# The last three chunks of a mixing stage written as one stretch: router of the last but one chunk beside the last recurrence

## Chip, cores and metric

The kernel runs on one core of a Trainium2 chip. The metric is device time in microseconds (us), the median of three runs. The kernel has an attention stage (about the first half of the span), a mixing stage (to about 1645 us) and an expert stage. Only the end of the mixing stage is touched.

## The reference, cut to what matters

After the attention layer x has 32 x 256 tokens of 128 values. Three residual layers follow, and all of them pass through the code that is changed:

```python
x = x + layernorm(ffn(layernorm(x)))            # silu/gelu, 128-512-512-512-128, ternary weights
# recurrence over the 256 tokens of each of the 32 sequences
xi = einsum('btd,hd->bth', layernorm(x), Wi) + bi
h_new = tanh(xt + h @ Wh.T + bh)                # step by step in t
x = x + layernorm(hs)
# router, shared expert and 32 routed experts
xn = layernorm(x)
logits = xn @ gate_w                            # 32 columns
topk_ids, topk_val = argmax(logits), max(logits)
xs = xn * sigmoid(topk_val)
shared = (silu(xn @ shared_gate) * (xn @ shared_up)) @ shared_down
routed = expert[topk_ids](xs)                   # ragged products over tokens sorted by expert
x = x + layernorm(shared + routed)
```

## The kernel before, in words

The mixing stage (function `mixing_experts`) cuts the 8192 tokens into NC = 16 chunks of 512 tokens. A chunk holds 16 time steps (STEPS) of the 32 sequences, as four groups (CT) of 128 rows. Each engine has a program of its own with semaphores between them; each runs its instructions strictly in the order in which they are written. A function `rounds` calls `step(p, a, c, v, h, q, z, par)` on every engine: in round k chunk p = k loads, a = k-1 and c = k-2 are in the feed-forward layers, v = k-3 does its output norm and the recurrence, h = k-4 its state norm, q = k-5 router and shared expert, z = k-6 its scatter. Five rounds (k = 16 to 20) stand behind the loop. In the last three c is None, and each engine's `step` has a branch for them (TensorE, for example, calls router_turn at L1265 and following), which handles chunks 13, 14 and 15.

The parts of a round that matter here, with their engines and lines:

- *sums, residual, recurrence_norm* (VectorE, L1640 to L1650): the output of the feed-forward layer in PSUM bank `yp` is scaled, normed and added; xn3 is the normed input of the recurrence. The norm factor is computed on GpSimd (`rstd`, L1148 and L1150), here and for every norm below. A norm's statistics are L1607 and L1611, its use L1616.
- *recurrence* (v): TensorE turns xn3 (L1214) and multiplies it into bank `xi` (L1301). Then 16 steps follow, each a small product (L1221) and a tanh on ScalarE (L1477), each waiting for the other. TensorE turns the states back (`state_turn`, L1320) and ScalarE copies them to `hs` (L1524).
- *state_stats, third_sum, third_norm* (VectorE, chunk h): statistics of hs, the norm, the sum with x2 into `row_buf` (L1763), statistics of that, and xn4, the router's input. third_sum writes a row_buf that the scatter of two chunks earlier must have left (semaphores placed0, placed1).
- *router* (q): turn xn4 (L1214), copy (L1506), `logits` into bank `route` (L1284); `choose` on VectorE (L1671 to L1682) takes the maximum and the one-hot row; `gate` is a tanh on ScalarE (L1519), `gated` scales the row (L1688 to L1698); `ranks` (L1308 to L1313) counts on TensorE, again into `route`; `place` (L1716 to L1742) is 21 small dependent VectorE instructions which give the address of every token in the sorted order, `pos_i`. Chunk q+1's place needs chunk q's. Logits of the next chunk wait for `pos`, since they overwrite `route`.
- *shared expert* (q): `shared(0)` and `shared(1)`, each a gate and an up product of 512 columns (L1271), a tanh (L1493) and two VectorE products (L1631, L1635); `shared_down` (L1292) and the copy to row_buf (L1514).
- *scatter* (GpSimd, L1159): four indirect DMAs a chunk write the rows to `sorted_d` in HBM.

In round 18, chunk 15's recurrence runs beside the router of chunk 13; in round 19 the router of chunk 14 starts, behind the recurrence's last step; in round 20 the router of chunk 15. On TensorE in round 18 the recurrence steps stand between the parts: step 0 after the input product, one step after each product of shared(1), one after ranks, one after each quarter of shared_down, then the rest.

SyncE loads the expert weights once the last output of the feed-forward layer is there (p_y, at the start of round 18), waits for all scatters (placed0 and placed1) and then loads sorted rows for the expert stage (L1103). That stage reuses the banks `yp`, `turn`, `xi`, `route` and main.

Of the kernel before, what the change touches and what calls it, by code (L numbers as in the profile page):

```python
# [910 lines left out]
def mixing_experts(nc, early, x1_d, mix, wgu, row_buf, sorted_d, gate_up, down, sh_gate_up, sh_down, out):  # L911
# [6 lines left out]
    with ExitStack() as ctx:  # L918
# [109 lines left out]
        def rounds(eng, step):  # L1028
# [8 lines left out]
            for k in range(NC, NC + 5):  # L1037
                step(*row(k, k % 2))

# [36 lines left out]
        def _(sp):  # L1076
            def gate_up_weights(e):
                sp.dma_start(wgu[:, e:e + 8, :], gate_up[e:e + 8].rearrange("e d i -> d e i")).then_inc(s["wgu"], 16)

            def step(p, a, c, v, h, q, z, par):  # L1080
                if v is not None:
                    wait(sp, s["x2"], v)
                    sp.dma_start(x1v[:], chunk_of(x1_rows, v)).then_inc(s["xv"], 16)
# [8 lines left out]
                if isinstance(v, int) and v == NC - 1:  # L1092
                    sp.wait_ge(s["p_y"], NC)
                    gate_up_weights(E // 2)
                    gate_up_weights(E // 2 + 8)
                    for e in range(0, E, 8):
                        sp.dma_start(wd[:, e:e + 8], down[e:e + 8].rearrange("e (c p) d -> p e c d", p=P))\
                          .then_inc(s["wd"], 16)

            rounds(sp, step)  # L1100
# [19 lines left out]
        def _(pool):  # L1120
# [42 lines left out]
            def step(p, a, c, v, h, q, z, par):  # L1163
# [6 lines left out]
                if c is None and z is not None:  # L1170
                    if v is not None:
                        scatter(z, 1 - par, 0, CT)
                    if h is not None:
                        rstd("h", h)
                        rstd("e", h)
                    scatter(q, par, 0, CT)
                    return
# [10 lines left out]
            rounds(pool, step)  # L1188
# [22 lines left out]
        def _(pe):  # L1211
# [14 lines left out]
            def step(p, a, c, v, h, q, z, par):  # L1226
                slots = iter(range(STEPS))

                def rnn(n=1):
                    if v is not None:  # L1230
                        for _ in range(n):
                            t = next(slots, None)
                            if t is not None:
                                rnn_step(v, t)

# [26 lines left out]
                def shared(m):  # L1262

                    if m == 0:
                        wait(pe, s["h1"], HC * (min(q + 4, NC) if isinstance(q, int) else q + 4))  # L1265
                    wait(pe, s["shid"], IC * q + m)
                    if isinstance(q, int) and q == 0 and m == 0:
                        pe.wait_ge(s["wsh"], 32)
                    for k, (bank, done) in enumerate(((main[2], "p_sg"), (main[3], "p_su"))):
                        o = k * I + m * P  # L1270
                        pe.matmul(bank[:, :], sgu[:, o:o + P], xn4T[:], start=True, stop=True).then_inc(s[done], 1)  # L1271
                        if c is None and m == 1:
                            rnn()

                def router_turn():
# [3 lines left out]

                def logits():  # L1280
                    wait(pe, s["pos"], q)
                    wait(pe, s["xn4T"], q + 1)
                    for k in range(CT):
                        m_ = pe.matmul(route[:, k * E:(k + 1) * E], xn4T[:, k * P:(k + 1) * P], gate_sb[:],  # L1284
                                       start=True, stop=True)
                    m_.then_inc(s["p_logit"], 1)

                def shared_down():
                    wait(pe, s["shid"], IC * (q + 1))
                    for k in range(CT):  # L1290
                        for m in range(IC):
                            m_ = pe.matmul(main[2][:, k * P:(k + 1) * P], shid[:, m, k * P:(k + 1) * P], sd[:, m, :],  # L1292
                                           start=(m == 0), stop=(m == IC - 1))
                        if c is None and k < CT - 1:
                            rnn()
# [49 lines left out]
                if q is not None:  # L1345
                    router_turn()
# [612 lines left out]
```

## Time and profile before

| what | value |
|---|---|
| median of three runs | 1876.61 us (1874.46 to 1876.85) |
| profiled execution | 1876.14 us, span 1874.4 us |
| TensorE matmul busy | 1692.9 us (90%) |
| VectorE busy | 1332.6 us (71%) |
| GpSimd busy | 998.3 us (53%) |
| ScalarE busy | 885.9 us (47%) |
| TensorE clock granted, mean | 0.966 of 2.4 GHz |
| the drain (rounds 18 to 20) | 1572.6 us (sums of chunk 15) to 1644.65 us (last pos_i) |
| first transposition of the expert stage | 1654.60 us |

Times in the rows are microseconds from the span's start. The page cuts the span into 40 slices; slice 35 (1593 to 1640 us) has a TensorE share of seven tenths where the slices of the mixing stage before it have nine, and the lowest granted clock behind the attention stage, 6 of 10. In a timeline a row gives start and length, engine, line, output tile and input tiles, and in brackets how long the engine was idle before and who released it. A TensorE row of fp32 operands counts two passes for each product, so a gate product with its up product is x4.

### The profile page before, as it was taken

What the parts mean: (1) busy time and instruction counts of PE and PEld (TensorE: products, weight loads), DVE (VectorE), ACT (ScalarE), POOL (GpSimd) and SP (SyncE); (2) the same over time, 40 slices, a digit from 0 to 9 for tenths busy, and PEclk for the clock granted to TensorE, in tenths of its full rate; (3) what the DMA queues carried; (4) which work ended last, traced back from release to release, by engine and by line L of the source; (5) the groups of instructions that cost most, each with busy time, mean ns of one, the idle gap of its engine ahead of it and who ended that gap; (6) DMA issues with size and microseconds to landing.
All of it is one profiled execution on the core that took longest, in us unless ns stands there. A gap on an engine that the chain in (4) does not pass through costs nothing.

```text
span 1874.4 us, 43412 instructions
## 1 busy us (share of the span) xinstructions
PE 1692.9 (90%) x12768; PEld 1239.1 (66%) x12768; DVE 1332.6 (71%) x4113; ACT 885.9 (47%) x1955; POOL 998.3 (53%) x1825
## 2 busy tenths in 40 slices
PE   4999999999999999985999999999999997768885
PEld 3666666666666666653778888888887885445553
DVE  6777777777777777754456777777777764657775
ACT  2555555555555555541444444444444442123332
POOL 5777667677767777761322333333333332237776
PEclk9999999999999999996999999999999999689998
DMA  1010111111011111200011000000001004234441
GB/s 40 10 48 31 51 51 51 51 51 46 30 51 51 51 51 51 79 13 29 23 57 57 29 29 29 29 28 28 31 31 34 27 28 160 79 115 126 122 114 36
DMA packets 78236, 95.72 MB, mean 51 GB/s; under 512 B 7046, under 2 KB 62995, under 8 KB 78160
## 3 DMA queue, kind: packets, MB, share of 16 engines
q1 hardware_dynamic: 70992, 77.91, 13.3%
q0 software_dynamic: 7168, 16.87, 2.5%
q8 instruction: 40, 0.66, 0.1%
q14 instruction: 36, 0.29, 0.1%
HBM read 53.14 MB, written 43.69 MB: 52 GB/s over the span
## 4 chain that ended last, share of the span: by engine, by line
PE 40%; DVE 6%; issue 3%; POOL 2%; ACT 1%; DMA 0%; DVEq 0%; POOLq 0%; ACTq 0%; SPq 0%
PE main L1245 7%; PE main L1247 6%; PE main L1254 6%; PE main L1271 3%; PE yp L1404 3%; PE xi L1221 2%; PE main L1432 2%; PE main L1388 2%; PE main L1391 2%; PE main L1389 2%; PE main L1292 1%; PE turn L1214 1%; POOL out L1204 1%; PE xi L1301 1%; PE route L1284 1%
## 5 line engine op out<-in xcount | busy, mean ns | idle before, releaser
L648 ACT ACTIVATE wgu<-score 128x384 f32<-128x384 f32 x512 | 223.1, 489 | 99.6 <-PE score L472 94.3
L317 POOL TENSOR_SCALAR_AFFINE_SELECT wgu<-wgu 128x512 f32<-128x512 f32 x256 | 163.8, 640 | 154.1 <-ACT wgu L648 145.3
L1245 PE MATMUL main<-hT_high,h_high 128*128 128x512 f32 x512 | 221.2, 432 | 0.9 <-ACT hT_high L1500 0.9
L1247 PE MATMUL main<-hT_high,h_low 128*128 128x512 f32 x512 | 201.6, 394 | 0.0
L495 PE MATMUL outp<-wgu 128*64 128x256 f32 (+1 forms) x2048 | 197.0, 335 | 0.7 <-POOL wgu L317 0.6
L495 PEld LDWEIGHTS outp<-wgu 128*64 128x64 f32 x2048 | 128.2, 137 | 58.2 <-issue 17.3
L1254 PE MATMUL main<-hT_low,h_high 128*128 128x512 f32 x512 | 137.8, 390 | 0.1
L529 PE MATMUL back<-wout,wgu 128*128 128x128 f32 x1024 | 131.8, 283 | 0.0
L790 DVE TENSOR_TENSOR wgu<-spread,wgu 128x512 f32<-128x512 f32 x128 | 87.0, 679 | 62.3 <-PE spread L515 57.2
L1432 PE MATMUL main<-wgu,xgT 128*128 x192 | 105.5, 631 | 23.4 <-DVE xgT L1875 17.1
L1831 DVE SCALAR_TENSOR_TENSOR th<-th,main 128x512 f32<-128x512 f32 x64 | 43.8, 685 | 115.3 <-ACT th L1567 115.3
L529 PEld LDWEIGHTS back<-wout,wgu 128*128 128x128 f32 x1024 | 121.8, 195 | 4.9 <-issue 4.9
L1221 PEld LDWEIGHTS xi<-state,wh_sb 128*128 128x128 f32 x512 | 93.4, 195 | 41.0 <-ACT state L1477 24.1
L658 ACT ACTIVATE wgu<-outp 128x512 f32<-128x512 f32 x128 | 76.4, 597 | 89.4 <-PE outp L495 87.4
L1477 ACT ACTIVATE state<-xi,bias 128x32 f32<-128x32 f32 x256 | 73.0, 285 | 86.5 <-PE xi L1221 85.2
L1204 POOL DMA_INDIRECT out<-res,idx x96 | 100.5, 1047 | 25.0 <-issue 25.0
L501 PE MATMUL total<-wgu,pick 128*32 128x256 f32 (+1 forms) x2048 | 111.0, 335 | 0.0
L1254 PEld LDWEIGHTS main<-hT_low,h_high 128*128 128x128 f32 x512 | 96.1, 188 | 21.8 <-DVE hT_low L1747 0.8
L1143 POOL TENSOR_TENSOR hT_low<-wgu,hT_high 128x512 fp32r<-128x512 f32 x64 | 83.0, 1298 | 48.9 <-ACT wgu L1487 48.8
L666 ACT ACTIVATE wgu<-back 128x512 f32<-128x512 f32 x128 | 76.4, 597 | 64.1 <-PE back L544 62.6
L1245 PEld LDWEIGHTS main<-hT_high,h_high 128*128 128x128 f32 x512 | 97.0, 189 | 13.3 <-ACT hT_high L1500 1.4
L1247 PEld LDWEIGHTS main<-hT_high,h_low 128*128 128x128 f32 x512 | 97.1, 190 | 12.2 <-issue 0.2
(270 smaller groups left out, 4212.0 us busy)
## 6 DMA issues: line engine op xcount, KB each, us to landing
sorted_d<-row_buf SPq DMA_DIRECT2D x26, 772.0 KB, 3.7
xg<-sorted_d SPq DMA_DIRECT2D x48, 386.0 KB, 3.2
wgu<-in_gate_up SPq DMA_DIRECT2D x4, 2048.0 KB, 8.6
xa<-in_x SPq DMA_DIRECT2D x32, 128.0 KB, 3.5
xr<-in_x SPq DMA_DIRECT2D x32, 128.0 KB, 3.2
x_d<-x SPq DMA_DIRECT2D x32, 128.0 KB, 1.9
x1c<-x_d SPq DMA_DIRECT2D x16, 256.0 KB, 2.8
x1v<-x_d SPq DMA_DIRECT2D x16, 256.0 KB, 2.8
```

The source lines that it names most:

```text
L317: pool.affine_select(out=blocks, in_=blocks, compare_op=ALU.is_ge, fill=0.0, base=0, pattern=[[0, 4], [1, P]], channel_multiplier=-1).then ...
L495: m = pe.matmul(outp[DV * i:DV * (i + 1), p % 2, k * P:T], val[par][:, k, h, :], weights(h, k), start=(k == 0), stop=(k == 1), tile_positi ...
L501: m = pe.matmul(total[AUG * j:AUG * (j + 1), k * P:T], pick[:, g, :], weights(GH * g + j, k), start=(g == 0 and k == 0), stop=(g == GROUPS ...
L529: m = pe.matmul(back[:, i * P:(i + 1) * P], onT[1 - par][:, c, i * P:(i + 1) * P], wout[:, c, :], start=(c == 0 and i == 0), stop=(c == PA ...
L648: act.activation(prob[:, h // 2 % (RING // 2), :, h % 2, :], score[h % BANKS][:, 0:SC].rearrange("p (c q) -> p c q", q=P), ACT.Exp).then_i ...
L790: dve.tensor_tensor(o, spread[:], o, ALU.mult).then_inc(s["onT"], 1)
L1204: pool.indirect_dma_start(out=out_rows[:, :], out_offset=bass.IndirectOffsetOnAxis(ap=idx[k][:, n:n + 1], axis=0), in_=res[k][:, n, :], in ...
L1221: pe.matmul(xi[:, o:o + B], wh_sb[:], state[:, prev:prev + B], start=False, stop=(t == STEPS - 1), skip_group_check=True).then_inc(s["p_st ...
L1245: pe.matmul(main[m % 2][:, :], w[0][:, k, m * P:(m + 1) * P], src[0][:, k, :], start=(k == 0), stop=False)
L1247: pe.matmul(main[m % 2][:, :], w[1][:, k, m * P:(m + 1) * P], src[0][:, k, :], start=False, stop=False)
L1254: mm = pe.matmul(main[m % 2][:, :], w[0][:, k, m * P:(m + 1) * P], src[1][:, k, :], start=False, stop=(k == HC - 1))
L1432: pe.matmul(main[2 * (r % 2) + i][:, :], xgT[r % 2][:, i * P:(i + 1) * P], wgu[:, bass.ds(e, 1), :].rearrange("p o i -> p (o i)"), start=T ...
```

## The change

The three special rounds are replaced by one function `drain(n2, n1, n0)` per engine, for chunks 13, 14 and 15, called after round 17. The parts become functions of their chunk, their side of the double buffers, and (logits, ranks, choose, place) their PSUM bank. Chunk 14 uses `yp` in the place of `route`. The parts are put in another order:

```diff
-            for k in range(NC, NC + 5):
+            for k in range(NC, NC + 2):
                 step(*row(k, k % 2))
+            drain(NC - 3, NC - 2, NC - 1)
```

TensorE, the branch of the rounds 18 to 20 and what stands for it (in shared(1) a step stood after each product, in shared_down after each quarter but the last):

```diff
-                if c is None and q is not None:
-                    router_turn()
-                    logits()
-                    shared(0)
-                    if v is not None:
-                        wait(pe, s["xn3"], v + 1)
-                        turn4(xn3[:], "p_xn3T")
-                        recurrence_in()
-                        rnn()
-                    if v is None and h is None:
-                        ranks()
-                    shared(1)
-                    if v is not None or h is not None:
-                        ranks()
-                    rnn()
-                    shared_down()
-                    rnn(STEPS)
-                    if v is not None:
-                        state_turn()
-                    return
+            def drain(n2, n1, n0):
+                rnn = recurrence(n0)
+                wait(pe, s["xn4"], n2 + 1)
+                wait(pe, s["hs"], n1 + 1)
+                turn4(xn4[:], "p_xn4T")
+                wait(pe, s["pos"], n2)
+                logits(n2, route)
+                shared(n2, 0)
+                wait(pe, s["xn3"], n0 + 1)
+                wait(pe, s["xn4T"], n2 + 1)
+                turn4(xn3[:], "p_xn3T")
+                recurrence_in(n0)
+                rnn()
+                shared(n2, 1)
+                rnn()
+                ranks(n2, route)
+                rnn(3)
+                shared_down(n2, rnn)
+                rnn(2)
+                wait(pe, s["xn4"], n1 + 1)
+                wait(pe, s["xn3T"], n0 + 1)
+                turn4(xn4[:], "p_xn4T")
+                rnn(2)
+                wait(pe, s["y"], n0 + 1)
+                logits(n1, yp)
+                rnn(STEPS)
+                wait(pe, s["xn4T"], n1 + 1)
+                state_turn(n0)
+                wait(pe, s["sh_out"], n2 + 1)
+                shared(n1, 0)
+                ranks(n1, yp)
+                shared(n1, 1)
+                shared_down(n1, lambda: None)
+                wait(pe, s["xn4"], n0 + 1)
+                wait(pe, s["hs"], n0 + 1)
+                turn4(xn4[:], "p_xn4T")
+                wait(pe, s["pos"], n2 + 1)
+                logits(n0, route)
+                wait(pe, s["sh_out"], n1 + 1)
+                shared(n0, 0)
+                ranks(n0, route)
+                shared(n0, 1)
+                shared_down(n0, lambda: None)
```

ScalarE's drain (before, gate(13) stood behind the tanh of step 2, the copy shared_out(13) behind that of step 6, and chunk 14 began behind state_turned(15)):

```diff
+                rnn = recurrence(n0)
+                router_turned(n2)
+                shared(n2, 0)
+                recurrence_turned(n0)
+                rnn()
+                shared(n2, 1)
+                rnn()
+                gate(n2)
+                rnn(6)
+                shared_out(n2, n2 % 2)
+                rnn(3)
+                router_turned(n1)
+                rnn(STEPS)
+                state_turned(n0)
+                gate(n1)
+                shared(n1, 0)
+                shared(n1, 1)
+                shared_out(n1, n1 % 2)
+                router_turned(n0)
+                shared(n0, 0)
+                gate(n0)
+                shared(n0, 1)
+                shared_out(n0, n0 % 2)
```

VectorE, the three rounds and the drain:

```diff
-                    if v is not None:
-                        sums()
-                        residual()
-                        recurrence_norm()
-                        shared(0)
-                        choose()
-                        gated()
-                        state_stats()
-                        shared(1)
-                        third_sum()
-                        place()
-                        third_norm()
-                    elif h is not None:
-                        state_stats()
-                        third_sum()
-                        shared(0)
-                        choose()
-                        gated()
-                        shared(1)
-                        third_norm()
-                        place()
-                    else:
-                        choose()
-                        shared(0)
-                        gated()
-                        shared(1)
-                        place()
+                e, o = n1 % 2, n0 % 2
+                sums(n0)
+                residual(n0, o)
+                recurrence_norm(n0, o)
+                shared(n2, 0)
+                choose(n2, route)
+                state_stats(n1)
+                shared(n2, 1)
+                gated(n2, o)
+                third_sum(n1, e)
+                place(n2, o, route)
+                third_norm(n1, e)
+                choose(n1, yp)
+                state_stats(n0)
+                shared(n1, 0)
+                gated(n1, e)
+                third_sum(n0, o)
+                shared(n1, 1)
+                third_norm(n0, o)
+                place(n1, e, yp)
+                choose(n0, route)
+                shared(n0, 0)
+                gated(n0, o)
+                shared(n0, 1)
+                place(n0, o, route)
```

GpSimd's drain:

```diff
+                rstd("y", n0)
+                rstd("x", n0)
+                scatter(n2 - 1, n2 % 2, 0, CT)
+                rstd("h", n1)
+                rstd("e", n1)
+                scatter(n2, n1 % 2, 0, CT)
+                rstd("h", n0)
+                rstd("e", n0)
+                scatter(n1, n0 % 2, 0, CT)
+                scatter(n0, n1 % 2, 0, CT)
```

GpSimd's order is the one that the three rounds had. So is SyncE's: residual rows of chunk 15, the wait for p_y, the weights. The rounds 0 to 17 issue the same instructions as before.

## Rows read from the trace of the kernel before

**Rows 1.** Chain that ended last, drain: start us, us, engine tile line.
```profile
1608.90 0.61 ACT hs L1524
...
1648.71 2.59 DMA sorted_d<-row_buf,pos_i
...
1651.37 3.10 DMA xg<-sorted_d
```

**Rows 2.** Waits, 1572 to 1656 us: us in total, times, longest.
```profile
PE turn L1457 <- DMA xg<-sorted_d: 13.0, 1, 13.0
```

**Rows 3.** Busy time by windows; PEclk, DMA share and GB/s end each line.
```profile
1594.00:1598.00 4.00, 4.00 (x20) 4.00 (x20) 3.72 (x19) 0.78 (x3) 0.93 (x2) 0.50 1.02 370
...
1610.00:1613.00 3.00, 2.22 (x12) 1.85 (x10) 1.52 (x10) 0.60 (x1) 1.23 (x2) 0.50 0.00 0
```

**Rows 4.** VectorE's timeline, drain: start us, us, line, out<-in [idle before <-releaser].
```profile
1589.67 0.17 DVE L1688 TENSOR_SCALAR gate_val<-tanh_top 128x4 f32<-128x4 f32 x1 [4.85 <-ACT tanh_top L1519]
...
1591.01 0.86 DVE L1607 BATCH_NORM_STATS2 bstat_h<-hs 128x6 f32<-128x128 f32 x4
...
1592.21 0.65 DVE L1631 SCALAR_TENSOR_TENSOR th<-th,main 128x512 f32<-128x512 f32 x1
...
1593.73 1.11 DVE L1616 TENSOR_SCALAR hs<-hs,bmv_h,brs_h 128x128 f32<-128x128 f32 x4
...
1596.81 0.15 DVE L1716 TENSOR_TENSOR counts<-counts,route 128x32 f32<-128x32 f32 x1
...
1602.07 1.11 DVE L1616 TENSOR_SCALAR xn<-row_buf,bmv_e,brs_e 128x128 f32<-128x128 f32 x4
...
1609.60 0.87 DVE L1607 BATCH_NORM_STATS2 bstat_h<-hs 128x6 f32<-128x128 f32 x4 [6.42 <-ACT hs L1524]
...
1631.85 0.29 DVE L1671 TENSOR_REDUCE top<-route 128x4 f32<-128x128 f32 x1 [2.01 <-PE route L1284]
...
1633.15 0.29 DVE L1682 TENSOR_TENSOR onehot<-rtop,first 128x128 bf16<-128x128 f32 x1
...
1637.96 0.69 DVE L1631 SCALAR_TENSOR_TENSOR th<-th,main 128x512 f32<-128x512 f32 x1 [0.51 <-ACT th L1493]
...
1639.36 0.18 DVE L1716 TENSOR_TENSOR counts<-counts,route 128x32 f32<-128x32 f32 x1
...
1644.48 0.17 DVE L1742 CAST pos_i<-pos 128x4 int32<-128x4 f32 x1
```

**Rows 5.** TensorE's timeline in the drain, matmuls.
```profile
1593.71 1.23 PE L1292 MATMUL main<-sd,shid 128*128 128x128 f32 x4 [3.77 <-DVE shid L1635]
...
1611.51 1.89 PE L1284 MATMUL route<-gate_sb,xn4T 128*128 128x32 f32 x8 [0.78 <-ACT xn4T L1506]
...
1613.21 3.76 PE L1271 MATMUL main<-xn4T,sgu 128*128 128x512 f32 x4
...
1623.54 2.05 PE L1292 MATMUL main<-sd,shid 128*128 128x128 f32 x16 [1.63 <-DVE shid L1635]
...
1625.43 0.60 PE L1214 MATMUL turn<-ident,xn 128*128 128x128 f32 x4
...
1636.17 1.99 PE L1271 MATMUL main<-xn4T,sgu 128*128 128x512 f32 x4 [0.41 <-DVE shid L1635]
```

**Rows 6.** ScalarE's timeline in the drain.
```profile
1587.91 0.60 ACT L1493 ACTIVATE th<-main 128x512 f32<-128x512 f32 x1 [1.58 <-PE main L1271]
...
1589.18 0.29 ACT L1477 ACTIVATE state<-xi,bias 128x32 f32<-128x32 f32 x1 [0.50 <-PE xi L1221]
...
1596.52 0.29 ACT L1477 ACTIVATE state<-xi,bias 128x32 f32<-128x32 f32 x1 [0.99 <-PE xi L1221]
...
1607.40 0.29 ACT L1477 ACTIVATE state<-xi,bias 128x32 f32<-128x32 f32 x1 [0.73 <-PE xi L1221]
```

**Rows 7.** Instructions that write or read tile sorted_d, 1575 to 1655 us.
```profile
L1159 POOL DMA_INDIRECT sorted_d<-row_buf,pos_i x16: 956/960/1053, 1580.7 to 1648.7; - x16
...
DMA to landing us min/median/max: 3.1/6.1/7.1
```

More of the change, by code:

```diff
@@ L1234, in rnn, with shared @@
                                 rnn_step(v, t)
+                return rnn
+            def shared(q, m):
+                if m == 0:
+                    wait(pe, s["h1"], HC * (min(q + 4, NC) if isinstance(q, int) else q + 4))
+                wait(pe, s["shid"], IC * q + m)
+                if isinstance(q, int) and q == 0 and m == 0:
+                    pe.wait_ge(s["wsh"], 32)
+                for k, (bank, done) in enumerate(((main[2], "p_sg"), (main[3], "p_su"))):
+                    o = k * I + m * P
+                    pe.matmul(bank[:, :], sgu[:, o:o + P], xn4T[:], start=True, stop=True).then_inc(s[done], 1)
@@ new lines, in logits, with shared_down @@
+            def logits(q, bank):
+                wait(pe, s["xn4T"], q + 1)
+                for k in range(CT):
+                    m_ = pe.matmul(bank[:, k * E:(k + 1) * E], xn4T[:, k * P:(k + 1) * P], gate_sb[:],
+                                   start=True, stop=True)
+                m_.then_inc(s["p_logit"], 1)
+            def shared_down(q, between):
+                wait(pe, s["shid"], IC * (q + 1))
+                for k in range(CT):
+                    for m in range(IC):
+                        m_ = pe.matmul(main[2][:, k * P:(k + 1) * P], shid[:, m, k * P:(k + 1) * P], sd[:, m, :],
+                                       start=(m == 0), stop=(m == IC - 1))
+                    if k < CT - 1:
+                        between()
+                m_.then_inc(s["p_sd"], 1)
@@ L1236, in layer, with state_turn, step @@
+            def state_turn(v):
+                wait(pe, s["step"], STEPS * (v + 1))
+                for k in range(CT):
+                    m_ = pe.transpose(turn[:, k * P:(k + 1) * P], state[:, k * P:(k + 1) * P], ident[:])
+                m_.then_inc(s["p_state"], 1)
+            def step(p, a, c, v, h, q, z, par):
+                rnn = recurrence(v)
                 def layer(w, src, first, m):
@@ L1260, in first_layer @@
                         layer(h1_part, hT_part[0], True, m)
[L1262 to L1272, printed above, removed]
-                            rnn()
-                def router_turn():
+                first_layer(0)
+                if q is not None:
                     wait(pe, s["xn4"], q + 1)
@@ L1278, in router_turn @@
                     turn4(xn4[:], "p_xn4T")
[L1280 to L1294, printed above, removed]
-                            rnn()
-                    m_.then_inc(s["p_sd"], 1)
@@ L1344, in step @@
-                first_layer(0)
-                if q is not None:
-                    router_turn()
                 first_layer(1)
                 if q is not None:
-                    logits()
-                    shared(0)
+                    wait(pe, s["pos"], q)
+                    logits(q, route)
+                    shared(q, 0)
                 if a is not None:
```

445 lines of the change are left out of this document (211 added, 234 removed).

## The prediction

> **What bounds the kernel now.** I read the page's busy shares first (the table above). TensorE has the largest, but they are averages over stages with other limits, and the edit lies in a stretch of some 80 us in which no engine is full. So I went to the chain that ended last. It holds TensorE and ScalarE through the last recurrence (its last step is followed by the copy of the turned states, hs, at 1608.90), then alternates between VectorE, TensorE and ScalarE, and leaves the mixing stage through the last scatter (1648.71) and the first load of sorted rows (1651.37) [rows 1]. The waits say the same from the other end: the expert stage's first transposition stood 13.0 us behind that load, behind nothing else [rows 2]. DMA moved nothing at 1610 to 1613 [rows 3], so the expert weights, asked for at the start of the drain, have landed. Whatever moves the last pos_i (VectorE, 1644.48, 0.17 us long, ending 1644.65) moves the whole expert stage with it, one for one.
>
> VectorE's own timeline then shows what the drain waits for [rows 4]. After sending the router norm of chunk 14 at 1602.07 it has nothing until hs of chunk 15 lands: 6.42 us idle. Only then do the logits of chunk 14 run, though their input was there at 1603.2. The logits of chunk 15 wait for place(14), which frees the bank `route`: VectorE idles 2.01 us before top at 1631.85.
>
> From hs (1608.90) to the last pos_i (1644.65) is 35.75 us.
>
> **The change part by part.** The two loop steps before the drain are the same instructions, and SyncE's queue has the same order (residual rows, wait for p_y, weights), so everything up to the transposes of xn3 stays. No instruction is added or removed but waits and the order; the operations cost what their rows say.
>
> *Start of the drain.* VectorE no longer sits 4.85 us before gated(13) (row 1589.67) with the second half of the shared product behind it. It takes state_stats(14) in that idle time (1.2 us; rows 1591.01 to 1592.21), then shared(13,1). TensorE now issues gate, up and then recurrence step 1, where it had put step 1 between them, so the tanh of step 1 is late by one product, about half a microsecond. shared(13,1) starts on VectorE when its tanh is there (1587.91 plus 0.60 [rows 6], with the hop 1588.6), and from here VectorE is continuously busy: shared 1.4 (1637.96 to 1639.36) to 1590.0; gated 1.34 (1589.67 to 1591.01) to 1591.4; third_sum(14) 3.08 (1593.73 to 1596.81) to 1594.5; place(13) 5.26 (1596.81 to 1602.07) to 1599.75; third_norm(14) 1.11 to 1600.9. That is 2.3 us sooner than the 1603.2 of before [rows 4].
>
> *The recurrence.* TensorE no longer stands 3.77 us before shared_down (row 1593.71) [rows 5]. Steps 2 to 4 follow at 0.79 to 1.02 us each (a tanh of 0.29 and the idle time before it, rows 1589.18 and 1607.40), steps 5 to 7 with a quarter of shared_down each at 1.28 (row 1596.52) [rows 6], step 8 at about 1.5 by my estimate, as the copy to row_buf stands before it on ScalarE, step 9 at 1.02: it is done near 1598. Here a wait is added: the transposes of xn4(14) stand in TensorE's queue ahead of steps 10 and 11, and xn4(14) comes at 1600.9. So recurrence, logits and everything behind stand some 3 us. Then: four transposes about 1.1 (last tanh 1607.40 to hs 1608.90 is 1.50, of it 0.29 tanh and the hop), step 10's tanh at 1602.4, the copy xn4T on ScalarE 1602.6 to 1603.2, step 11's tanh 1603.4; logits(14) issue for 1.70 (1611.51 to 1613.21) from 1603.35 [rows 5], so step 12's tanh is at 1605.6; three more steps of 1.02 give 1608.65; hs 1.50 later, 1610.15. **The recurrence ends 1.25 us later than before.** It is the price of the change. choose(14) runs from 1605.3 to 1606.9 in VectorE's idle time, free.
>
> A rule that would change this term: the Trainium skill, TensorE: Matmul & The Clock Gate, Part 1, says that sustained matmul activity releases the clock from its lower level. The trace shows TensorE busy for all of 1594 to 1598 with shared_down and recurrence steps and the granted clock at 0.50, the 1.2 GHz level [rows 3]; the rule read plainly doesn't hold for such small products. By the rule the stretch would run at 2.4 GHz, by the row it stays at 1.2. The sum goes by the row.
>
> *Behind hs, VectorE's list from 1610.85 (hs plus the 0.70 from 1608.90 to 1609.60):*
> - state_stats(15) 1.2, to 1612.1. Before, the norm factor from GpSimd then left a gap; now shared(14,0) lies in it.
> - shared(14,0). Its products start right after the state transposes at 1610.0, where before turn, copy and logits lay between. At 1.2 GHz the pair takes 3.76 (row 1613.21), to 1613.8, and the product that waits for it 0.69: VectorE is free at 1614.4.
> - gated(14) 1.34, third_sum(15) 3.08: 1618.8.
> - shared(14,1) 1.4 to 1620.3: products from 1614.5, done 1618.3 even at 1.2 GHz. GpSimd's factor for xn4(15) is ready at the same moment.
> - third_norm(15) 1.15, place(14) 5.3: 1626.75.
> - choose(15) 1.6 (1631.85 to 1633.44), at once: beside place(14) TensorE did shared_down(14) from 1620.3 (2.05), transposes 0.60 (row 1625.43), ScalarE the copy 0.6, and logits(15), which no longer wait for place(14), 1.9: done 1625.4. The 2.01 wait is gone. 1628.35.
> - shared(15,0) 1.4, its products long ready: 1629.8. gated(15) 1.34: 1631.15, and beside it ranks and the products of shared(15,1) from 1629.85.
> - shared(15,1). At 2.4 GHz, as in row 1636.17, VectorE starts 1.79 after the product and is done 1.40 later (1637.96 to 1639.36): 1633.05. At 1.2 GHz, as in row 1613.21, 1634.25. I take the middle, 1633.65: the same product had the upper level once and the lower level twice in the drain.
> - place(15) 5.29 (1639.36 to 1644.65): **1638.9**, between 1638.3 and 1639.5.
>
> So 28.75 us stand behind hs, not 35.75: 7.0 saved, 1.25 paid, 5.75 gained (5.1 to 6.3 by the clock of one product). In the main what goes is choose(14) and its logits, the wait for GpSimd's factor and the wait for the route bank; what is late next is VectorE itself, nearly without a gap.
>
> *GpSimd's queue.* scatter(13) stands ahead of the norm factors of chunk 15, as before: its start, two hops after pos(13), is 1599.9, its four issues end by 1605, before 1612. scatter(14) starts at 1627 and ends by 1632, before 1639. Both free. The scatters' landing must precede third_sum two chunks on. For scatter(12) that is tight: its first is issued at 1580.7, the last of its four about 1584.6, landings take up to 7.1 us [rows 7], so 1591.7, and third_sum's add, 1.15 behind its start, wants it at 1592.5 (before: 1593.73 plus 1.15, 1594.9). It is covered by 0.8 us; uncovered it costs one for one.
>
> *Behind the drain* scatter, landing, load and the table load of ScalarE (hidden by these) are as before. ranks and logits in the bank of the output products cost nothing: VectorE has read it at the drain's start, and it is next wanted by the expert stage.
>
> *The sum.* The profiled execution took 1876.14 (span 1874.40 plus 1.74 around it), 0.47 under the median 1876.61. 1876.14 - 5.75 = 1870.4 for that execution, 1870.9 for the median: I say 1871.0.
>
> **The rivals.**
> A, *the lower clock through the tail.* shared_down(14) at 2.05 rests on row 1623.54, a stretch at the upper level. The skipped idle time and a new pattern of products can leave it at the lower one, where a quarter with its step took 1.28, about 1.02 of it the quarter, so 4.1. Then transposes end at 1625.6, logits(15) at 1628.25, choose starts 1.5 late, and the products of chunk 15 become the bound on both halves (second gate at 1632.6, place from 1635.8 or 1637.0): last pos_i 1641.1 to 1642.3, gain 2.4 to 3.6, time 1873.0 to 1874.2. For it: in the drain the clock was low for most of the time. Against: two gate and up pairs of 3.76 us each precede shared_down, and so they did before, where the clock had risen by then.
> B, *the upper clock in the recurrence.* Without the 3.77 us stall the clock, high around 1589, might stay. Steps of 0.79, transposes of 0.60 and logits (about half of 1.9) save some 2.5 to 3 behind xn4(14): gain 8.5, time 1868.1. Against: the 3 us in which TensorE stands before xn4(14), and the clock of [rows 3].
> C, *scatter(12) lands behind the weights.* VectorE would stand in third_sum(14), and with it TensorE's queue at the transposes of xn4(14), in front of the recurrence. The weights fill the DMA engines at 1594 to 1598 still, share 1.02 [rows 3]; I take 1600.2. Landing then makes the add 7.7 us late and the recurrence as much: a loss of 7.7 less the gain of 5.75, 2.0 slower, time 1878.6. It decides from a landing later than 1598.3. Against: no landing above 7.1 us, and the same scatter had this traffic beside it before.
> D, *the gain is swallowed* by something that bounds the first expert tile anyway: weights, the table load, SyncE. Time 1876.6. Against: [rows 2, 3].
>
> **How the numbers follow.** Forecast 0.62, A 0.20, B 0.07, C 0.04, D 0.07. The runs of before spread over 2.4 us, and the expert stage may shift by as much; what a measurement can tell from no change is about 0.2%, 3.75 us, so the border is 1872.9. The forecast's own range is 1869.5 to 1872.5. A's upper part and some of its lower lie within 0.2%, D all, C passes the border only at its worst; a part of A that gains 3.6 and lucky runs count as faster. Faster 0.73, same 0.23, slower 0.04. Range 1868.0 to 1874.5: it takes in B's edge and A, and leaves out C and D.
>
> **What would show it.** VectorE without a gap above 0.3 us from shared(13,1) to xn4(14), near 12.3 us long. TensorE standing 2.5 to 3.5 us before the transposes of xn4(14). hs(15) 1.0 to 1.5 us later than 1608.90, 28 to 30 us before the last pos_i. No wait of top for logits in the last choose. The forecast is wrong if TensorE waits again for logits or shared_down after hs (A), if the recurrence ends no later than before (B), or if third_sum(14) waits for a DMA (C).

## The result and the profile after

The changed kernel takes 1871.07 us (median of 12 runs, 1869.30 to 1872.66) against 1875.09 us for the kernel before in 12 runs of the same comparison (1870.94 to 1876.85): ratio 0.998, 95% interval 0.9972 to 0.9987, so 2.4 to 5.2 us faster. The forecast was 1871.0. The forecast gain was 5.75 us, though, and the measured one is about 4; the two totals agree to a tenth by luck, because the kernel before came out 1.5 us under the 1876.61 of its first three runs. What has to be explained is therefore a gain of 4 in place of 5.75.

In what follows shared(14,1) is the second half of the shared expert of chunk 14, and a pair is its gate product with its up product on TensorE; chunk numbers stand in brackets behind the other parts too.

I measure the drain from VectorE's first instruction on the last output of the feed-forward layer (start of sums) to the end of the last pos_i, and cut it at the start of the copy hs. The start of sums moves by itself: 1572.61 us in the profile of before, 1570.10 in that of the changed kernel, with the same instructions ahead of it. Over the 14 profiles of this study it lies between 1568.73 and 1574.25, for either order, so differences of single spans are no evidence and the two parts below are.

| profile | sums to hs | hs to last pos_i | drain |
|---|---|---|---|
| before | 36.29 | 35.75 | 72.04 |
| changed | 37.45 | 30.43 | 67.88 |

VectorE's timeline of the changed kernel, to be laid beside [rows 4]; columns are start, length, engine, line, output and inputs, and in brackets the idle time and its releaser:

```profile
1586.04 0.69 DVE L1668 SCALAR_TENSOR_TENSOR th<-th,main 128x512 f32<-128x512 f32 x1 [2.40 <-ACT th L1515]
...
1587.44 0.16 DVE L1722 TENSOR_SCALAR gate_val<-tanh_top 128x4 f32<-128x4 f32 x1
...
1588.77 1.11 DVE L1660 TENSOR_SCALAR hs<-hs,bmv_h,brs_h 128x128 f32<-128x128 f32 x4
...
1597.09 1.12 DVE L1660 TENSOR_SCALAR xn<-row_buf,bmv_e,brs_e 128x128 f32<-128x128 f32 x4
1602.59 0.29 DVE L1704 TENSOR_REDUCE top<-yp 128x4 f32<-128x128 f32 x1 [4.38 <-issue]
...
1608.25 0.88 DVE L1651 BATCH_NORM_STATS2 bstat_h<-hs 128x6 f32<-128x128 f32 x4 [4.08 <-ACT hs L1539]
...
1623.57 0.17 DVE L1773 CAST pos_i<-pos 128x4 int32<-128x4 f32 x1
1624.54 0.29 DVE L1704 TENSOR_REDUCE top<-route 128x4 f32<-128x128 f32 x1 [0.80 <-PE route L1261]
...
1627.09 0.69 DVE L1668 SCALAR_TENSOR_TENSOR th<-th,main 128x512 f32<-128x512 f32 x1 [0.97 <-ACT th L1515]
1628.11 0.69 DVE L1672 SCALAR_TENSOR_TENSOR shid<-main,th 128x512 f32<-128x512 f32 x1 [0.33 <-PE main L1256]
...
1631.30 0.69 DVE L1668 SCALAR_TENSOR_TENSOR th<-th,main 128x512 f32<-128x512 f32 x1 [1.15 <-ACT th L1515]
...
1637.81 0.17 DVE L1773 CAST pos_i<-pos 128x4 int32<-128x4 f32 x1
```

The 4.85 us ahead of gate_val are gone; from 1586.04 to the end of xn at 1598.21 VectorE has no gap. Behind hs the gaps of before are gone too, but four stand in the last chunk: 0.80 before top, 0.97 and 0.33 in shared(15,0), 1.15 in shared(15,1), 3.25 us together.

TensorE's timeline of the changed kernel:

```profile
1598.27 1.12 PE L1224 MATMUL turn<-ident,xn 128*128 128x128 f32 x4 [3.16 <-DVE xn L1660]
...
1611.43 1.98 PE L1256 MATMUL main<-xn4T,sgu 128*128 128x512 f32 x4 [0.69 <-DVE shid L1672]
1617.20 3.78 PE L1269 MATMUL main<-sd,shid 128*128 128x128 f32 x16 [3.79 <-DVE shid L1672]
1620.77 1.06 PE L1224 MATMUL turn<-ident,xn 128*128 128x128 f32 x4
1622.61 1.89 PE L1261 MATMUL route<-gate_sb,xn4T 128*128 128x32 f32 x8 [0.78 <-ACT xn4T L1521]
1624.31 3.76 PE L1256 MATMUL main<-xn4T,sgu 128*128 128x512 f32 x4
```

3.16 us of wait stand before the transposes of xn4(14), as the forecast had it. But there is a second wait that it gave no weight: 3.79 us before shared_down(14), since shid(14,1) stands behind third_sum(15) on VectorE. And shared_down(14) takes 3.78 us there, where [rows 5] had 2.05. The busy times by windows of the changed kernel say why (TensorE's busy time first, the granted clock third from the end):

```profile
1613.40:1617.20 3.80, 0.01 (x2) 0.00 (x1) 3.54 (x13) 0.00 (x0) 1.20 (x2) 0.91 0.00 0
1617.20:1620.80 3.60, 3.60 (x17) 3.60 (x18) 3.14 (x15) 0.00 (x0) 0.00 (x0) 0.50 0.00 0
```

TensorE did nothing for 3.8 us, the clock fell within them, and shared_down, the transposes and the logits behind it ran at the 1.2 GHz level: 0.50 in the second window, and the transposes took 1.06 us where [rows 5] had 0.60.

Behind the drain nothing changed: the wait of the first transposition of the expert stage has its old length and releaser [rows 2], and it ends 9.90 us behind the last pos_i, 9.95 before.

```profile
PE turn L1489 <- DMA xg<-sorted_d: 13.0, 1, 13.0
```

### The profile page after: what moved, and what is told of

Read it like the earlier page. It is cut to its first block and busy times, and to the rows that moved or that the text cites. A ratio compares the mean times of both kernels' runs of the same rounds, so it can differ in the third digit from the quotient of the medians.

```text
span 1868.1 us, 43413 instructions
## 1 busy us (share of the span) xinstructions
PE 1687.7 (90%) x12768; PEld 1238.0 (66%) x12768; DVE 1331.2 (71%) x4113; ACT 886.1 (47%) x1955; POOL 998.2 (53%) x1825
```

## The experiments

All times in us; the ratio is to the kernel before in the same comparison. There are three comparisons, and their medians are not to be set against each other: the kernel before took 1875.34 us beside e1 to e4, 1873.23 beside e5 to e8 and 1875.12 beside e9 and e10. The first three columns come from one profile each.

| run | sums to hs | hs to pos_i | drain | median | ratio, 95% interval |
|---|---|---|---|---|---|
| e1 router of 14 behind | 32.72 | 33.99 | 66.71 | 1869.24 | 0.9965, 0.9952 to 0.9979 |
| e2 filled gap | 37.53 | 28.20 | 65.73 | 1869.82 | 0.9966, 0.9954 to 0.9978 |
| e3 one bank | 37.43 | 31.01 | 68.44 | 1871.86 | 0.9984, 0.9975 to 0.9993 |
| e4 steps ahead | 34.39 | 29.63 | 64.02 | 1868.87 | 0.9965, 0.9951 to 0.9979 |
| e5 one order in before | 30.21 | 35.77 | 65.98 | 1868.98 | 0.9979, 0.997 to 0.9988 |
| e6 e4 and filled gap | 34.34 | 28.42 | 62.76 | 1867.07 | 0.9965, 0.9952 to 0.9978 |
| e7 e6 and filled steps | 34.33 | 27.68 | 62.01 | 1865.43 | 0.9958, 0.9944 to 0.9972 |
| e8 norm before place | 33.21 | 27.84 | 61.05 | 1865.79 | 0.9963, 0.995 to 0.9975 |
| e9 e8 and fillers | 34.19 | 27.28 | 61.47 | 1865.56 | 0.9949, 0.9935 to 0.9963 |
| e10 gate first | 39.65 | 29.30 | 68.95 | 1872.83 | 0.9986, 0.9977 to 0.9995 |
| r1 before again | 35.89 | 33.44 | 69.33 | 1875.17 | one run |
| r2 changed again | 37.45 | 30.38 | 67.83 | 1872.09 | one run |

**Is the clock the missing part?** e2 fills the 3.79 us before shared_down(14):

```diff
                 shared(n1, 1)
+                wait(pe, s["pos"], n2 + 1)
+                for _ in range(7):
+                    pe.matmul(route[:, :], sgu[:, 0:P], xn4T[:], start=True, stop=True)
                 shared_down(n1, lambda: None)
```

> Adds seven products of 512 columns, used by nothing, into the idle bank route between shared(14,1) and shared_down(14), where TensorE of the changed kernel stood 3.79 us and its granted clock fell to 0.50. Theory (clock): it stays at 1.00, shared_down(14) takes 2.05 instead of 3.78 us, VectorE's waits of 0.80 before the last choose and of 0.97 and 0.33 in shared(15,0) go: 2.1 us less, up to 0.6 more if the last gate product also runs at the upper level; drain near 65.8, time near 1869. Rival (order: the logits are late because shid(14,1) stands behind third_sum(15) on VectorE, whatever the clock): drain stays at 67.9, time 1871.

Measured: drain 65.73, as expected, time 0.9966. TensorE of that kernel, timeline and windows:

```profile
1617.46 6.17 PE L1438 MATMUL route<-xn4T,sgu 128*128 128x512 f32 x14
1623.47 1.95 PE L1269 MATMUL main<-sd,shid 128*128 128x128 f32 x16
1625.26 0.60 PE L1224 MATMUL turn<-ident,xn 128*128 128x128 f32 x4
1626.69 1.05 PE L1261 MATMUL route<-gate_sb,xn4T 128*128 128x32 f32 x8 [0.83 <-ACT xn4T L1524]
```

```profile
1617.40:1623.40 6.00, 6.00 (x15) 2.66 (x14) 5.52 (x22) 0.00 (x1) 1.20 (x2) 1.00 0.00 0
1623.40:1625.20 1.80, 1.80 (x17) 1.73 (x16) 1.53 (x8) 0.00 (x0) 0.00 (x0) 1.00 0.00 0
```

Added work, used by nothing, made the stretch behind hs 2.23 us shorter. With the clock up, hs to the last pos_i is 28.20, where the forecast's sum said 28.75. The order rival falls: VectorE's order is the same. The gain does not come from shared_down(14) itself. The added products took 6.17 us where 3.79 were idle, so it began 49.31 us after the start of sums instead of 47.10, and ended 0.4 us later than in the changed kernel. What came sooner stands behind it at the upper level: transposes 0.60, logits 1.05, the pair of shared(15,0) 1.96 instead of 3.76.

**What the new wait before xn4(14) costs.** Two runs attack it, from either side. e4 writes three more steps ahead of it, on TensorE (and rnn(6) for rnn(3) on ScalarE):

```diff
-                rnn(2)
+                rnn(5)
                 wait(pe, s["xn4"], n1 + 1)
```

> Three more recurrence steps (10 to 12) are written ahead of the transposes of xn4(14), on TensorE and ScalarE, so they run in the 3.16 us in which TensorE stood there. Theory: the steps ahead fill the stall and the end of the recurrence comes 3.0 us sooner (hs near 34.4 us after the start of sums instead of 37.45), all behind it follows one for one: drain 64.9, time 1868. Rival: VectorE's list is the bound and the recurrence has slack, so the drain stays within 0.5 us of 67.9 and the time at 1871.

Measured: hs 34.39, where 34.4 was expected, and drain 64.02. TensorE still waits 1.38 us before the transposes; hs gained 3.06 us because three steps of 1.01 us no longer stand behind them. So the recurrence had no slack. The drain is 0.9 us under the expectation, as shared_down(14) ran at the upper level this time, although nearly as much idle time stood before it:

```profile
1615.08 2.05 PE L1269 MATMUL main<-sd,shid 128*128 128x128 f32 x16 [3.50 <-DVE shid L1672]
```

e8 makes xn4(14) earlier instead:

```diff
                 third_sum(n1, e)
-                place(n2, o, route)
                 third_norm(n1, e)
+                place(n2, o, route)
```

> The changed kernel with third_norm(14) ahead of place(13) on VectorE; TensorE's and ScalarE's order as changed. Theory: TensorE's wait of 3.16 us in front of xn4(14) is a wait for VectorE's place(13), 5.26 us long; with the norm first VectorE waits 1.4 us for GpSimd's factor, xn4(14) comes 24.4 us after the start of sums instead of 28.1, just when step 9 is done, hs at 34.3 instead of 37.45, drain 64.7. Rival: the idle 1.4 us and place(13) behind it delay choose(14) and all of VectorE, and half of the gain or more goes: drain 66.3 or more.

VectorE and TensorE of e8:

```profile
1595.99 1.11 DVE L1660 TENSOR_SCALAR xn<-row_buf,bmv_e,brs_e 128x128 f32<-128x128 f32 x4 [1.51 <-POOL brs_e L1156]
1597.14 0.19 DVE L1747 TENSOR_TENSOR counts<-counts,route 128x32 f32<-128x32 f32 x1
...
1602.37 0.29 DVE L1704 TENSOR_REDUCE top<-yp 128x4 f32<-128x128 f32 x1
...
1606.56 0.87 DVE L1651 BATCH_NORM_STATS2 bstat_h<-hs 128x6 f32<-128x128 f32 x4 [2.61 <-ACT hs L1539]
```

```profile
1597.16 0.66 PE L1224 MATMUL turn<-ident,xn 128*128 128x128 f32 x4 [0.25 <-DVE xn L1660]
```

VectorE gives 1.51 us to GpSimd's factor, and choose(14) follows place(13) at once where it had waited 4.38. TensorE waits 0.25 instead of 3.16. The drain, 61.05, is the shortest of all and 3.6 under the expectation. 1.1 of that is before hs: the clock rose in the last quarter of shared_down(13), and the transposes took 0.66. The rest is behind it, where shared_down(14) began low and took 3.63, but the clock was up when it was done: 0.60 for the transposes, 1.05 for logits.

**Is the gain the router beside the recurrence?** e1 puts the router of chunk 14 back behind it:

```diff
-                rnn(2)
-                wait(pe, s["xn4"], n1 + 1)
-                wait(pe, s["xn3T"], n0 + 1)
-                turn4(xn4[:], "p_xn4T")
-                rnn(2)
-                wait(pe, s["y"], n0 + 1)
-                logits(n1, yp)
                 rnn(STEPS)
-                wait(pe, s["xn4T"], n1 + 1)
                 state_turn(n0)
+                wait(pe, s["xn4"], n1 + 1)
+                wait(pe, s["hs"], n0 + 1)
+                turn4(xn4[:], "p_xn4T")
+                wait(pe, s["y"], n0 + 1)
+                logits(n1, yp)
```

(ScalarE's router_turned(14) goes behind state_turned(15), VectorE's choose(14) behind state_stats(15).)

> Router of chunk 14 (turn, copy, logits into the bank yp, choose) back behind the last recurrence step; the rest of the changed order stays. Theory 1, two things balance: in the changed kernel TensorE stood 3.16 us in front of xn4(14) and gave 1.7 us to logits between steps; without them the last tanh comes near 1601.2 and hs(15) near 1602.7 instead of 1607.55, but turn, copy and logits (3.6 us) then stand in front of the products of shared(14,0), which start near 1607.1 instead of 1607.3. So the drain (sums of chunk 15 to last pos_i, 72.04 us before, 67.88 changed) stays at 67.9 +- 0.6 and the time at 1871 +- 1: the gain comes from the bank, from the stalls taken out of the first round and from the waits, not from the router beside the recurrence. Rival: the gain is the router beside the recurrence, so this goes back to about 71 to 72 us of drain and 1874 to 1875 us.

Measured: 0.9965, not slower than the whole change; drain 66.71, 1.2 under it. hs at 32.72 shows what the order of round 18 is worth alone, and 33.99 behind it what the router costs there. Both points that the expectation named came so: hs at 32.7, and the products of shared(14,0) at 37.03 us after the start of sums, 37.21 in the changed kernel. That the drain is 1.2 shorter than the changed kernel's comes for the most part of the clock behind them (transposes 0.60, logits 1.05), not of the order. In this kernel the router beside the recurrence brought nothing: it moved 3.6 us of work in front of hs and paid with the wait and with logits between two steps.

**Where the gain is then.** e5 makes a single edit in the kernel before, in round 18:

```diff
                         choose()
-                        gated()
                         state_stats()
                         shared(1)
+                        gated()
                         third_sum()
```

> The kernel before with one edit: in round 18 VectorE does state_stats(14) and shared(13,1) ahead of gated(13); nothing else of the change. Theory: the stall of 3.77 us in front of shared_down(13) goes and hs(15) comes 3.6 us earlier (as in the run with the router back behind the recurrence, 32.7 us after the start of sums against 36.29), hs to last pos_i stays at 35.75 as before; drain 68.5 to 69.0 against 72.04, time 3.0 to 3.5 us under the kernel before, so most of the gain of the whole change. Rival: the gain needs the bank and the router beside the recurrence; this edit alone gives under 1 us.

Measured: ratio 0.9979, the same as the whole change's 0.998. Behind hs the part is 35.77 against 35.75, as expected. hs itself came at 30.21, 2.5 us sooner than expected, because the clock stayed up for all of shared_down(13); so the drain, too, is 2.5 to 3.0 under what was expected. The profiled run took 1866.36 us, where the median of e5's eleven runs is 1868.98, and e1, with the same order on VectorE and the lower level from the second quarter on, had hs at 32.72. Whether 30.21 is typical of e5 is therefore not shown. Timeline and windows of e5:

```profile
1586.25 0.71 PE L1292 MATMUL main<-sd,shid 128*128 128x128 f32 x4
```

```profile
1585.00:1591.00 6.00, 4.98 (x47) 4.29 (x45) 5.61 (x26) 2.59 (x9) 0.23 (x2) 1.00 0.99 331
1591.50:1597.50 6.00, 3.82 (x12) 3.01 (x12) 4.83 (x21) 1.65 (x7) 1.58 (x3) 0.50 0.72 259
```

A quarter took 0.71 instead of 1.23 [rows 5]. e10 is the reverse, the changed kernel with gated(13) first again:

```diff
                 choose(n2, route)
+                gated(n2, o)
                 state_stats(n1)
                 shared(n2, 1)
-                gated(n2, o)
```

> The changed kernel with one edit taken back: gated(13) again ahead of state_stats(14) and shared(13,1) on VectorE. Theory: VectorE idles for tanh_top(13) (about 4.7 us instead of 2.40 before shared(13,1)), all of its list to xn4(14) is 2.3 us later (half of what this order cost in the kernel before, as gate(13) stands behind step 1 now and not step 2), TensorE's wait before xn4(14) begins later by as much and hs comes 2.3 us later: drain 70.2, so this one order carries more than half of the 4.2 us that the change gained. Rival: the stall before xn4(14) has room for it and the drain stays at 67.9 to 68.4.

hs came at 39.65, 2.20 later, as expected; VectorE waited 4.58 for tanh_top:

```profile
1590.63 0.17 DVE L1722 TENSOR_SCALAR gate_val<-tanh_top 128x4 f32<-128x4 f32 x1 [4.58 <-ACT tanh_top L1534]
```

The part behind hs was 1.1 us shorter, by the clock:

```profile
1623.20 3.63 PE L1269 MATMUL main<-sd,shid 128*128 128x128 f32 x16 [3.79 <-DVE shid L1672]
1626.67 0.60 PE L1224 MATMUL turn<-ident,xn 128*128 128x128 f32 x4
1628.10 1.05 PE L1261 MATMUL route<-gate_sb,xn4T 128*128 128x32 f32 x8 [0.83 <-ACT xn4T L1521]
```

The order and the idle time before shared_down(14) are those of the changed kernel and shared_down(14) is nearly as slow, but the clock rose at its end, and VectorE waited 0.28 us before the last choose instead of 0.80. So the drain grew by 1.07 only, not by the 2.3 expected, and the ratio 0.9986 cannot be told from 0.998. The order is confirmed in hs, its price in the total is not resolved here. The ratio says one thing more: without this order the rest of the change is still faster than the kernel before (0.9977 to 0.9995), so this order alone is enough for the gain, but it is not the only way to some of it.

**What the second bank is worth.** e3 gives chunk 14 the bank `route` again:

```diff
-                logits(n1, yp)
+                wait(pe, s["pos"], n2 + 1)
+                logits(n1, route)
...
-                wait(pe, s["pos"], n2 + 1)
+                wait(pe, s["pos"], n1 + 1)
                 logits(n0, route)
```

> Chunk 14 uses the bank route again for logits, ranks, choose and place, so logits(15) wait for place(14); all else as changed. Theory: logits(15) start near 1623.8 instead of 1622.61, choose and the products of shared(15,0) 1.2 us later: drain 69.1, time 1872.3. Rival: the bank is most of the gain (the wait of 2.01 us of before and the products behind it, 3 us or more): drain 71, time 1874.

The wait is back, as a row of VectorE shows, 1.2 us longer than in the changed kernel:

```profile
1626.48 0.29 DVE L1705 TENSOR_REDUCE top<-route 128x4 f32<-128x128 f32 x1 [2.01 <-PE route L1261]
```

The drain grew by 0.56: the last gate product ran at 2.4 GHz here (0.51 us of wait before its use instead of 1.15), which takes half of it back. The theory's mechanism stands and its size is within the clock's scatter; the rival, 3 us, falls.

**More fillers.** e6 is e4 with seven products into an idle bank before shared_down(14).

> The version with three more steps ahead of the transposes of xn4(14), and seven products used by nothing before shared_down(14), there 3.50 us of idle TensorE. Theory (clock): in the profile without them shared_down(14) already ran at the upper level, but the last gate product did not (3.78 for the pair) and VectorE waited 1.36 and 0.39 for it; with them the pair takes 2.0 and the drain goes from 64.02 to 62.8; where the clock's phase was less lucky more. Rival: as shared_down was already fast, nothing is left: 64.0.

Measured 62.76, as expected: the pair of shared(15,1) took 1.99, VectorE waited 0.42. In this profile the clock was also up for all of shared_down(13) and the steps to 12, and hs still stands at 34.34, as in e4: the faster steps only made the wait before xn4(14) longer, 3.02 us instead of 1.38. e7 adds a product behind each of the steps 8 to 13, with `ident` and `sgu` as operands:

```diff
+                def filled(n):
+                    for _ in range(n):
+                        rnn()
+                        pe.matmul(main[0][:, :], ident[:], sgu[:, :], start=True, stop=True)
```

> As the run before it, and a product of 512 columns used by nothing behind each of the recurrence steps 8 to 13. Theory: TensorE's granted clock rises to the upper level within these steps, a step then takes 0.79 us instead of 1.01, logits(14) 1.05 instead of 1.88, transposes 0.60 instead of 1.1: drain 61.5 to 62.3. Rival: at the lower level each product (0.86 us) stands in front of the next step's product and makes a step 1.2 us long before the clock rises; the recurrence ends later and the drain is 64 or more.

The drain is 62.01, as the theory had it, yet not by its way: hs stands at 34.33, as without fillers. The clock rose, and logits took 1.05 and the state transposes 0.63, but at the lower level the fillers had stood in front of steps; transposes of xn4(14) began at 30.23 us after sums, against 28.09 in e6. The two cancel. Only the part behind hs gained. e9 is e8 with fillers behind steps 8, 9, 10 and 12 to 14 and before shared_down(14).

> third_norm(14) ahead of place(13), and products used by nothing behind recurrence steps 8, 9, 10 and 12 to 14 and seven before shared_down(14). Drain of the version with the norm first was 61.05 us, with the recurrence stage at the lower level of the clock. Theory (clock): the fillers lift it some 5 us into them, the last four steps take 0.79 us, the state transposes 0.6: hs 1.2 us earlier, behind it nothing (VectorE's list is full there), drain 59.6 to 60.4, time 1 us under that version. Rival: fillers stand in the way of steps at the lower level and drain is 61 or more.

hs came at 34.19, 1.0 later than in e8: the rival. Behind hs it was 27.28, the shortest of all. The drain is no better than e8's. By the ratio e9 is ahead (0.9949), but its interval overlaps those of e7 and e8. The version to take is e8: it moves one call, and it beats the kernel before by 0.9963. Against the changed kernel's 0.998 the two intervals still touch (up to 0.9975, from 0.9972); the drains, 61.05 against 67.88 and 67.83, say it more clearly.

**How far single profiles can be trusted.** Both kernels were profiled again.

> The kernel before, profiled once more, to see how far its drain of 72.04 us depends on where the clock's rises and falls fall in it. Theory: its steps and products stand at the lower level over most of the drain in any run, so 71 to 73 us with the sums-to-hs part at 36.3 +- 0.6. Rival: the profile taken first was a slow one, and the drain is 70.5 or less; then the gains read from single profiles (4.2 us of the change, 6.1 of the one reordered gate, 11.0 of the norm first) are all too large by that much.

> The changed kernel, profiled once more. Theory: hs again 37.4 +- 0.3 us after the start of sums, as VectorE's list sets it; the part from hs to the last pos_i, 30.43 us in the first profile, is between 28 and 31, by whether TensorE's clock is up in shared_down(14) and in the products of chunk 15. Rival: it is 30.4 again within 0.2 us, and the lower level there belongs to this order and not to the run.

The changed kernel repeats itself, 37.45 and 30.38, as the rival of r2 had it. That the lower level belongs to its order does not follow: e10 has the same order behind hs and had the upper one from the transposes on. The kernel before does not repeat itself: its drain is 69.33, and the rival of r1 is right. Most of the difference is behind hs, 33.44 instead of 35.75. The windows of that second profile (granted clock third from the end):

```profile
1613.00:1618.00 5.00, 4.94 (x12) 2.60 (x12) 3.77 (x15) 0.60 (x1) 1.63 (x3) 0.55 0.00 0
1618.00:1624.00 6.00, 2.76 (x21) 1.60 (x22) 5.17 (x19) 0.69 (x2) 0.11 (x1) 1.00 0.00 0
```

The clock rose just before 1618, in front of the pair of shared(14,1) which then took 1.98 us, where the profile before the change had it rise behind that pair. So the 72.04 from which the forecast counted was a drain on the long side, and gains read from it are up to 2.7 us too large. By the two profiles of each kernel the drain gained 1.5 to 4.2 us; the 12 runs of each say that the whole kernel gained 2.4 to 5.2.

## Why the prediction was right, and where it was wrong

- *Nothing moves before the drain; VectorE runs without a gap from shared(13,1) to xn4(14), 12.3 us.* Right: 1586.04 to 1598.21 is 12.17.
- *A new wait of 2.5 to 3.5 us before xn4(14).* Right: 3.16 and 3.21 in the two profiles.
- *hs 1.25 us later.* Right against the first profile of before, 1.16 (36.29 to 37.45); against the second it is 1.56, just outside the 1.0 to 1.5 that were named.
- *28.75 us behind hs, 7.0 less than before.* Wrong in size: 30.43 and 30.38, so 5.3 less than the first profile and 3.0 less than the second. What failed is the level of the clock behind the last wait: shared_down(14) at 2.05 and the transposes at 0.60 us, both taken from [rows 5], took 3.78 and 1.06, together 2.19 more, where the sum had logits(15) ready 1.35 us before place(14) ends. So VectorE waited 0.80 us before the last choose, and then 0.97 and 0.33 in shared(15,0), whose products the sum had "long ready"; place(14) itself ended 0.4 us sooner than in the sum, which leaves the 1.7. The slow shared_down alone would have cost nothing: in e10 it took 3.63, and with the clock up behind it neither the 0.80 nor the wait in shared(15,0) came. This is rival A's mechanism, given a chance of 0.20, with a smaller price than the 2.2 to 3.4 us that A named, since the clock had been up for the pair before and rose once more in the last pair. My argument against A, that two gate and up pairs precede shared_down, looked at the work and not at the 3.8 us of nothing between the work and shared_down. I had the numbers for that idle stretch in my own list (products done at 1618.3 at the latest, shid at 1620.3, so at least 2.0 us) and did not read them as idle time. e2 shows the clock to be the cause.
- *No wait of top for logits.* Wrong for the same reason: 0.80.
- *The clock stays low under shared_down and recurrence steps.* This held for the stretch of [rows 3] and for all but the first quarter in the changed kernel, but not in general: in e3, e4, e8 and the second profile of before the clock rose in or just before the fourth quarter of shared_down(13) (0.69 us in e3, where the two before it took 1.20). The sum that went by the row was right here; the reading that such small products do not release the clock was too strong.
- *What goes is choose(14), its logits, the norm factor's wait and the bank's.* As a list of what left the stretch behind hs it holds. As an account of the gain it was wrong: e1 does without the first of these and is not slower, and e5 has none of them and is as fast by the ratio; the part that they carry without round 18's order is the 0.9986 of e10. I had booked the end of round 18's stall as something that the new wait swallows, not as the gain it was.
- *Rival B* (clock up in the recurrence) did not come in the changed kernel. e5 shows that it can, in the order of before, worth 2.5 us; e6 shows that ahead of the transposes of xn4(14) it only lengthens the wait. *C* (scatter behind the weights): the changed kernel's third_sum(14) waited for no DMA. *D*: nothing was swallowed, from the last pos_i to the first transposition of the expert stage it is 9.90 us, 9.95 before.
- *The total*, 1871.0 for 1871.07, owes its last us to two errors that cancel: a gain of 1.7 too much, and a median of before of 1.5 too much.

## What to carry to other kernels

When work is moved beside a latency-bound chain, look at each place where the chain's engine must then wait for the moved work's input: here the overlap brought nothing with a wait of 3.16 us in it (e1), and writing the chain's own steps ahead of that wait, or the input's producer earlier, brought hs 3.1 and 4.2 us sooner (e4, e8). A reordering that takes an instruction with a late input from in front of others cost nothing here (e5) and should be tried alone first. A term taken from a row at the upper level of the clock needs its own look at what the engine does just before it; one profile of a stretch where the clock changes its level is good to a few us only.

## What the runs showed of the hardware

Idle time on TensorE was dearer than work: seven useless products of 512 columns made the drain 2.2 us shorter. shared_down, sixteen groups of small products, took 1.95 to 2.05 us at the upper level and 3.78 at the lower. In e1, e8 and e10 the clock rose at its end (3.58 to 3.63, then transposes at 0.60); in the changed kernel, its second profile and e3 it was still low in the transposes (1.06). Idle time alone does not say where the clock falls either: before shared_down(14) it fell within 3.79 us of idle time in the changed kernel and did not within 3.50 us in e4. A recurrence step, two products of 32 columns and a tanh, took 0.79 us at the upper and 1.01 at the lower level, though next to nothing is computed in it. And the levels fall differently from run to run: the same kernel before had drains of 72.04 and 69.33 us.
